# Sink scores as rows through memory, the last row of q spread by DMA, and LoRA products in two row groups

## The edit

`spread_q` and its selection matrix go. The 129th row of q is now the second row of each group of KE, and SyncE stores the four pieces in device memory and reads them back, broadcast to four partitions of QR. The sink scores are made before the LoRA factors instead of after them, as four rows of 512 in four column groups of TensorE; ScalarE copies them to SK, SyncE stores the four rows and reads them back element by element into the second columns of M2. The DVE copy into M2 goes, and the first maximum (`smax(0)`) waits for that read instead. The LoRA factors are made in two column groups, and `ct` multiplies them in two row groups. The last row of the scores uses one row of QR and KE instead of two.

```diff
+            sy.wait_ge(a_e2, 1)
+            sy.dma_start(qrow_d[:, :], KE[1:128:32, :]).then_inc(q_qrow, 16)
+            sy.wait_ge(q_qrow, 16)
+            sy.dma_start(QR[0:128:32, :],
+                         qrow_d.rearrange("(o n) s -> o (n s)", o=1).broadcast_to([4, S])
+                         ).then_inc(q_qr, 16)
+
+            sy.wait_ge(a_sk, 1)
+            sy.dma_start(sink_d[:, :], SK[0:128:32, :]).then_inc(q_srow, 16)
+            sy.wait_ge(q_srow, 16)
+            sy.dma_start(M2[:, :].rearrange("p (j k) -> p j k", k=2)[:, :, 1],
+                         sink_d.rearrange("n (j p) -> p (n j)", p=128),
+                         allow_slow_non_contiguous=True).then_inc(q_sk, 16)
...
-            def spread_q():
+            def sinks():
                 te.wait_ge(a_e2, 1)
-                te.wait_ge(q_sel, 16)
+                te.wait_ge(a_qk, 8)
+                te.wait_ge(q_k0, 32)
                 for n in range(4):
-                    ins = te.matmul(bank(n), SEL[:, n * 128:(n + 1) * 128], KE[:, :],
-                                    start=True, stop=True)
-                ins.then_inc(t_qr, 1)
-
-            def sinks():
-                te.wait_ge(a_lora, 1)
-                te.wait_ge(q_k0, 32)
-                for j in range(NT):
-                    te.matmul(PB[:, j:j + 1], QT[:, j * 128:(j + 1) * 128],
-                              K0M[:, :], start=True, stop=False)
-                    ins = te.matmul(PB[:, j:j + 1], QR[0:2, j * 128:(j + 1) * 128],
-                                    K0E[0:2, :], start=False, stop=True)
+                    te.matmul(PB[32 * n:32 * n + 32, 512:1024], K0M[:, :],
+                              QT[:, n * 512:(n + 1) * 512], start=True, stop=False,
+                              tile_position=(0, 32 * n))
+                for n in range(4):
+                    ins = te.matmul(PB[32 * n:32 * n + 32, 512:1024], K0E[32 * n:32 * n + 2, :],
+                                    KE[32 * n:32 * n + 2, :], start=False, stop=True,
+                                    tile_position=(32 * n, 32 * n))
                 ins.then_inc(t_sink, 1)
 
             def lora():
-                te.wait_ge(a_qr, 1)
+                te.wait_ge(a_sk, 1)
                 te.wait_ge(q_lora, 64)
+                for h in range(2):
+                    for n in range(2):
+                        te.matmul(PB[32 * n:32 * n + 32, h * 512:(h + 1) * 512], LDB[0:100, :],
+                                  DAB[0:100, h * 512:(h + 1) * 512], start=True, stop=True,
+                                  tile_position=(0, 32 * n))
                 for n in range(2):
-                    te.matmul(PB[0:4, n * 512:(n + 1) * 512], LDB[0:100, :],
-                              DAB[0:100, n * 512:(n + 1) * 512], start=True, stop=True)
...
             def scores(j):
                 if j == 0:
-                    te.wait_ge(v_sink, 1)
+                    te.wait_ge(a_lora, 1)
+                    te.wait_ge(q_qr, 16)
...
-                    ins = te.matmul(bank(n), QR[32 * n:32 * n + 2, j * 128:(j + 1) * 128],
-                                    KE[32 * n:32 * n + 2, :], start=False, stop=True,
+                    ins = te.matmul(bank(n), QR[32 * n:32 * n + 1, j * 128:(j + 1) * 128],
+                                    KE[32 * n:32 * n + 1, :], start=False, stop=True,
                                     tile_position=(32 * n, 0))
...
                 for n in range(2):
-                    ins = te.matmul(bank(6 + n), AB[0:4, c * 128:(c + 1) * 128],
-                                    UB[0:4, n * 512:(n + 1) * 512], start=True, stop=True)
+                    ins = te.matmul(bank(6 + n), AB[32 * n:32 * n + 4, c * 128:(c + 1) * 128],
+                                    UB[32 * n:32 * n + 4, :], start=True, stop=True,
+                                    tile_position=(32 * n, 0))
                 ins.then_inc(t_ct, 1)
...
-            spread_q()
+            sinks()
             vunit(21)
             vunit(22)
             lora()
             vunit(23)
             vunit(24)
-            sinks()
             vunit(25)
             ct(0)
             scores(0)
...
             def smax(j):
                 ve.wait_ge(t_s, j + 1)
+                if j == 0:
+                    ve.wait_ge(q_sk, 16)
                 ve.reduce_max(M2[:, 2 * j:2 * j + 1], bank(0, 4), axis=AX)
...
-            ve.wait_ge(t_sink, 1)
-            ve.tensor_copy(M2[:, :].rearrange("p (j k) -> p j k", k=2)[:, :, 1],
-                           PB[:, 0:NT]).then_inc(v_sink, 1)
             vevac(25)
             weff(0)
             smax(0)
```

More of the change, by code:

```diff
@@ L1 @@
 import numpy as np
-import ml_dtypes
 import concourse.bass as bass
@@ L39, in build_nc @@
     bvb_d = nc.dram_tensor("bvb", [128, D], F32, kind="ExternalInput")
-    k0m_d = nc.dram_tensor("k0m", [128, 1], F32, kind="ExternalInput")
-    k0e_d = nc.dram_tensor("k0e", [2, 1], F32, kind="ExternalInput")
+    k0m_d = nc.dram_tensor("k0m", [128, 32], F32, kind="ExternalInput")
+    k0e_d = nc.dram_tensor("k0e", [128, 32], F32, kind="ExternalInput")
     v0b_d = nc.dram_tensor("v0b", [128, D], F32, kind="ExternalInput")
@@ L46, in build_nc @@
     uaT_d = nc.dram_tensor("uaT", [50, D], F32, kind="ExternalInput")
-    ldT_d = nc.dram_tensor("ldT", [100, 4], F32, kind="ExternalInput")
-    lu_d = nc.dram_tensor("lu", [50, 4], F32, kind="ExternalInput")
-    sel_d = nc.dram_tensor("sel", [128, 512], BF16, kind="ExternalInput")
+    ldT_d = nc.dram_tensor("ldT", [100, 32], F32, kind="ExternalInput")
+    lu_d = nc.dram_tensor("lu", [50, 32], F32, kind="ExternalInput")
     out_d = nc.dram_tensor("out", [S, D], F32, kind="ExternalOutput")
+    qrow_d = nc.dram_tensor("qrow", [4, 512], BF16, kind="Internal")
+    sink_d = nc.dram_tensor("sink", [4, 512], F32, kind="Internal")
     xT_v = xT_d.rearrange("(c p) s -> p c s", p=128)
@@ L95, in build_nc @@
     AB = at("AB", D, BF16, region(D * 2))
[L96 to L99, removed]
+    UB = at("UB", 512, BF16, region(1024))
+    LDB = at("LDB", 32, BF16, region(64))
+    LUB = at("LUB", 32, BF16, region(64))
+    SK = at("SK", 512, F32, region(2048))
     WZ = at("WZ", 512, BF16, region(1024))
-    K0M = at("K0M", 1, BF16, region(32))
-    K0E = at("K0E", 1, BF16, region(32))
+    K0M = at("K0M", 32, BF16, region(64))
+    K0E = at("K0E", 32, BF16, region(64))
     BCOL = at("BCOL", 3, F32, region(32))
@@ L134, in build_nc @@
     q_xc = [sem(f"q_xc{i}") for i in range(6)]
-    q_bcol, q_bvb, q_v0b, q_bb, q_k0, q_sel = (
-        sem(n) for n in ("q_bcol", "q_bvb", "q_v0b", "q_bb", "q_k0", "q_sel"))
+    q_bcol, q_bvb, q_v0b, q_bb, q_k0, q_qrow, q_qr, q_srow, q_sk = (
+        sem(n) for n in ("q_bcol", "q_bvb", "q_v0b", "q_bb", "q_k0", "q_qrow", "q_qr",
+                                "q_srow", "q_sk"))
     q_lora, q_w = sem("q_lora"), sem("q_w")
@@ L141, in build_nc @@
     q_out = [sem(f"q_out{i}") for i in range(NS)]
-    t_qk, t_e2, t_qr, t_sink, t_v, t_s = (
-        sem(n) for n in ("t_qk", "t_e2", "t_qr", "t_sink", "t_v", "t_s"))
+    t_qk, t_e2, t_sink, t_v, t_s = (sem(n) for n in ("t_qk", "t_e2", "t_sink", "t_v", "t_s"))
     t_lora, t_ct, t_pv, t_ffn = (sem(n) for n in ("t_lora", "t_ct", "t_pv", "t_ffn"))
-    v_init, v_x0, v_wv, v_xc, v_v, v_sink, v_nm = (
-        sem(n) for n in ("v_init", "v_x0", "v_wv", "v_xc", "v_v", "v_sink", "v_nm"))
+    v_init, v_x0, v_wv, v_xc, v_v, v_nm = (
+        sem(n) for n in ("v_init", "v_x0", "v_wv", "v_xc", "v_v", "v_nm"))
     v_rl, v_y, v_ag1, v_weff, v_z, v_ag2 = (
         sem(n) for n in ("v_rl", "v_y", "v_ag1", "v_weff", "v_z", "v_ag2"))
-    a_wqk, a_wv, a_xc, a_qk, a_e2, a_qr, a_exp, a_ps = (
-        sem(n) for n in ("a_wqk", "a_wv", "a_xc", "a_qk", "a_e2", "a_qr", "a_exp", "a_ps"))
+    a_wqk, a_wv, a_xc, a_qk, a_e2, a_sk, a_exp, a_ps = (
+        sem(n) for n in ("a_wqk", "a_wv", "a_xc", "a_qk", "a_e2", "a_sk", "a_exp", "a_ps"))
     a_lora, a_ln1, a_r1, a_n1, a_x1b, a_ln2, a_r2, a_n2, a_out = (
@@ L191, in _ @@
             load_x(3, 1)
-            sy.dma_start(SEL[:, :], sel_d[:, :]).then_inc(q_sel, 16)
             sy.dma_start(V0B[:, :], v0b_d[:, :]).then_inc(q_v0b, 16)
@@ L339, in sinks @@
                 ins.then_inc(t_sink, 1)
             def lora():
-                te.wait_ge(a_qr, 1)
+                te.wait_ge(a_sk, 1)
                 te.wait_ge(q_lora, 64)
-                for n in range(2):
-                    te.matmul(PB[0:4, n * 512:(n + 1) * 512], LDB[0:100, :],
-                              DAB[0:100, n * 512:(n + 1) * 512], start=True, stop=True)
-                for n in range(2):
-                    ins = te.matmul(PB[0:4, (2 + n) * 512:(3 + n) * 512], LUB[0:50, :],
-                                    UAB[0:50, n * 512:(n + 1) * 512], start=True, stop=True)
+                for h in range(2):
[3 more added lines that the diff above has]
+                                  tile_position=(0, 32 * n))
@@ L350, in lora @@
```

(42 more changed lines are left out.)

## What the kernel has to compute

```python
x = L0_attn_x
q = einsum('bsd,pd->bsp', x, w_q) + b_q          # 129 columns
k = einsum('bsd,pd->bsp', x, w_k) + b_k
v = einsum('bsd,ed->bse', x, w_v) + b_v
k_full = concatenate([k_0, k], axis=1)
v_full = concatenate([v_0, v], axis=1)
attn = softmax(einsum('bqp,bkp->bqk', q, k_full))
x = layernorm(x + x + einsum('bqk,bkd->bqd', attn, v_full))
w2 = up_aux @ (lora_up @ (lora_down @ down_aux))  # rank 4
x = layernorm(x + einsum('bsi,oi->bso', x, W) + b + einsum('bsi,oi->bso', x, w2))
```

## Baseline

| what | value |
|---|---|
| time, median of 3 runs | 313.92 us (313.74 to 313.99) |
| span of the profiled execution, slowest core (core 2) | 312.1 us |
| spans of the 8 cores in it | 307.6 to 312.1 us |
| mean granted TensorE clock of core 2 | 0.946 |
| PE busy | 283.9 us (91%) |
| DVE busy | 184.8 us (59%) |
| ACT busy | 123.8 us (40%) |
| chain that ended last | PE 82%, DMA 7%, SPq 4%, DVE 2%, issue 2%, ACT 1% |

### One profiled run, no edit

One profiled execution on the slowest core, in us unless ns is written; L12 is line 12 of the kernel. 1 busy time (PEld: TensorE's weight loads), 2 busy tenths in 40 slices (PEclk: granted clock), 3 DMA queues, 4 the chain that ended last, 5 costly groups with the idle time before them and its releaser, 6 DMA issues.

```text
span 312.1 us, 4266 instructions; the slowest of 8 cores (307.6 to 312.1 us)
## 1 busy us (share of the span) xinstructions
PE 283.9 (91%) x1308; PEld 121.6 (39%) x1334; DVE 184.8 (59%) x308; ACT 123.8 (40%) x199; POOL 125.5 (40%) x90
## 2 busy tenths in 40 slices
PE   7543699999999999999999999999999999999980
PEld 3110244444444333334444444444444444444430
DVE  0222107521232787887797797787787787776572
ACT  2100622302230222344654654555555555552363
POOL 1000000093000124278845845844944944946340
PEclk9955599999997899999999999999999999999997
DMA  5999998079990135445357559557557555441333
GB/s 120 300 312 336 330 313 271 3 100 147 254 343 7 32 62 57 79 78 103 101 103 202 168 102 205 159 111 204 163 106 204 166 103 138 121 82 68 101 101 137
DMA packets 63846, 47.51 MB, mean 152 GB/s; under 512 B 51770, under 2 KB 52922, under 8 KB 63824
## 3 DMA queue, kind: packets, MB, share of 16 engines
q1 hardware_dynamic: 60928, 40.64, 49.4%
q0 software_dynamic: 2896, 6.60, 9.4%
HBM read 28.67 MB, written 8.39 MB: 119 GB/s over the span
## 4 chain that ended last, share of the span: by engine, by line
PE 82%; DMA 7%; SPq 4%; DVE 2%; issue 2%; ACT 1%; ACTq 0%; DVEq 0%
PE PB L382 36%; PE PB L281 18%; PE PB L395 15%; DMA BCOL<-bcols 6%; PE PB L358 5%; PE PB L361 2%; PE PB L272 2%; PE PB L274 2%; SPq L170 1%; PE PB L373 1%; SPq L165 1%; DMA x1t<-x1b 1%; SPq L167 1%; DVE M L482 1%; PE PB L316 1%
## 5 line engine op out<-in xcount | busy, mean ns | idle before, releaser
L382 PE MATMUL PB<-VH,pt 128*128 128x512 bf16 x500 | 112.8, 379 | 0.7 <-issue 0.2
L382 PEld LDWEIGHTS PB<-VH,pt 128*128 128x128 bf16 x512 | 48.8, 98 | 60.7 <-issue 4.0
L281 PE MATMUL PB<-WV,XT 128*128 128x512 bf16 x250 | 62.3, 404 | 9.8 <-ACT KT L619 7.0
L395 PE MATMUL PB<-WEFF,x1t 128*128 128x512 bf16 x251 | 57.3, 379 | 1.4 <-DMA x1t<-x1b 1.2
L738 POOL TENSOR_SCALAR ring<-ring,R,NM 128x1024 f32<-128x1024 f32 x16 | 19.2, 1198 | 70.0 <-ACT x1b L647 70.0
L476 DVE TENSOR_TENSOR VH<-PB,BVB 128x512 bf16<-128x512 f32 x32 | 21.4, 688 | 40.0 <-PE PB L281 39.0
L626 ACT ACTIVATE p<-PB,NM 128x2048 bf16<-128x2048 f32 x16 | 31.5, 1967 | 30.3 <-DVE NM L484 30.2
L281 PEld LDWEIGHTS PB<-WV,XT 128*128 128x128 bf16 x256 | 25.4, 102 | 45.0 <-issue 19.9
L741 POOL TENSOR_TENSOR ring<-ring,BB 128x1024 f32<-128x1024 f32 x16 | 37.7, 2356 | 2.4
L733 POOL TENSOR_TENSOR ring<-ring,VT 128x1024 f32<-128x1024 f32 x16 | 37.6, 2351 | 2.4
L482 DVE TENSOR_REDUCE M<-PB 128x1 f32<-128x2048 f32 x16 | 36.6, 2290 | 2.1 <-PE PB L361 2.1
(11 more groups left out here) (70 smaller groups left out, 193.3 us busy)
## 6 DMA issues: line engine op xcount, KB each, us to landing
out<-ring SPq DMA_DIRECT2D x15, 512.0 KB, 2.9
stg<-xT SPq DMA_DIRECT2D x6, 1024.0 KB, 17.0
stg<-wvT SPq DMA_DIRECT2D x4, 1024.0 KB, 18.2
ring<-x POOLq DMA_DIRECT2D x8, 512.0 KB, 21.2
ring<-x SPq DMA_DIRECT2D x8, 512.0 KB, 4.5
stga<-xT SPq DMA_DIRECT2D x4, 512.0 KB, 10.6
WEFF<-WT POOLq DMA_DIRECT2D x8, 256.0 KB, 10.9
WQS<-wqkT SPq DMA_DIRECT2D x4, 288.0 KB, 9.4
```

The costliest lines, as they stand in the source:

```text
L281: return te.matmul(bank(VBANK[u]), XT[:, c * S + t * 128:c * S + (t + 1) * 128], WV[:, c * D + n * 512:c * D + (n + 1) * 512], start=(c == ...
L382: ins = te.matmul(bank(4 + n), PT[i % 4][:, c * 128:(c + 1) * 128], VH[:, c * D + n * 512:c * D + (n + 1) * 512], start=(c == 0), stop=(c ...
L395: ins = te.matmul(bank(6 + n), X1T[i % 4][:, c * 128:(c + 1) * 128], WEFF[:, c * D + n * 512:c * D + (n + 1) * 512], start=(c == 0), stop= ...
```

## Timing with the edit

Run time went down by 2.6%.

The changed kernel takes 305.65 us (median of 4 runs, 305.06 to 306.06) beside 313.96 us of the kernel before: a ratio of 0.9742, 95% interval 0.9714 to 0.9771. The forecast was 307.4 us, range 304.0 to 312.0.

A forecast was written before the change was run, and what follows sets the result against it. TensorE was taken to bound the kernel around the change; savings of up to 9 us on core 2, less 1 to 3 us of waiting, with the slowest core deciding, gave about 6.5 us net: 307.4 us, range 304.0 to 312.0.

The forecast's parts named there:

- the sink stage: Sink products in core 2: 32 one-column matmuls, 3.31 us, become two rounds of four tiled matmuls; about 2.7 us won.
- the clock: Behind the one-column matmuls: granted clock 0.57 over 8 us costs about 3.4 us; full-width matmuls return most where it shows.
- The selection matmuls of q: Spread of q by selection matrices on TensorE, core 2: goes, 0.86 us.
- The LoRA products: Eight LoRA pairs of 0.53 us on TensorE: in two row groups each pair overlaps, about 0.25 us each, 2.0 us.
- the chain run through TensorE without a gap worth naming: Around the change: the waits run through TensorE's matmuls, so work taken from it there should reach the end.
- what the scatter takes back: VectorE's first maximum, due near 95 us, waits for sink scores landing at 94 to 98 us: 1 to 3 us lost.
- its own terms, 85 and 3 to 5 and 5 to 8: Sink transfers: rows exist near 85 us, store takes 3 to 5 us under load, four-byte scatter 5 to 8.
- 5.5 us less the wait: Cores without the slow clock gain about this; the slowest core decides, about 6.5 us net.
- The strongest counter-case: Scatter behind the loads lands at 107 us or later, VectorE and TensorE stand still, clock falls: 317 us; slower 0.13.

The follow-up runs named there:

- e2: Not a run: code name for the matmuls of the 129th columns of q and k; stretches are measured from the start of its first matmul.

## Review

### Why the forecast of a gain was right, and a little small

**The main cause is the sink stage.** With the one-column sink scores alone put back into the changed kernel it took 311.14 us instead of 305.65: 5.5 of the 8.3 us, of which up to 0.8 us is a wait for the q row that only this experiment has. One part is work: 32 one-column matmuls that held TensorE for 3.31 us became eight tiled ones of 512 columns in 0.65 us, 2.7 us less, as the forecast had it. The Trainium skill's page "TensorE: Matmul & The Clock Gate", section "Measured speedup vs the span model", has four row tiles 3.07 times as fast as one after another; here four full matmuls of the scores take 0.86 us and four row tiles 0.33 us, 2.6 times, so the trace agrees in kind.

**The other part is the clock.** Behind the one-column matmuls the kernel before shows the granted clock at its lower level, 1.2 GHz, for part of the time, though TensorE is not idle. Three of its cores between 92 and 106 us, one of each kind:

```profile
core 0: us, PE busy (x), PEclk, DMA share, GB/s
92.00:106.00 14.00, 14.00 (x82) 1.00 0.12 47
core 1: us, PE busy (x), PEclk, DMA share, GB/s
92.00:106.00 14.00, 14.00 (x64) 0.76 0.00 0
...
core 4: us, PE busy (x), PEclk, DMA share, GB/s
92.00:106.00 14.00, 13.95 (x75) 0.88 0.01 4
```

Four cores show 0.76, two 0.88 and two 1.00. Between two levels, 0.76 over 14 us means about 6.7 us at the lower one, and 0.88 about 3.4. By those groups the stretch from the start of `e2` (the matmuls of the 129th columns) to the first product with the values is 39.8, 38.2 and 36.6 us: the lower clock costs 3.2 us on the worst cores and nothing on two. That it comes from the form of the matmuls and not from TensorE time in that place was shown by 3.24 us of full-width matmuls put there: the clock stayed at 1.00 on all cores and the kernel took 308.54 us. The forecast put this at 3.4 us, on the cores that show it; that was right. The same page of the Trainium skill, section "HAM oscillation — how this bites in real kernels", speaks of idle gaps as what lets the clock fall; here it fell with TensorE booked as busy for 14.00 of 14.00 us.

**The smaller terms.** The selection matmuls of q took 0.86 us and are gone, and the first scores show no wait for the transfers that took their place. No run put this part back alone, but core 0 closes the sum: its clock did not fall before, its first maximum waits for nothing after, and its stretch from `e2` to the first product shrank by 4.3 us, which is 2.66 for the sink stage, 0.86 for the selection matmuls and 0.81 for the LoRA products (worked out next).

The LoRA products were forecast at 2.0 us, 0.25 us for each of eight pairs. A pair went from 0.53 to 0.32 us, so it saves 0.21, and the two factors save 0.18 us together. With one row group put back the kernel took 306.55 us, 0.9 more than the changed kernel. The traces place 0.9 us behind the first product and, on the average of the cores, 0.3 to 0.4 us ahead of it: about 1.3 us in all, so this term was too large. Besides the smaller saving of a pair, two things lower it. The third pair hides behind VectorE, through which the chain of the kernel before already turned once (core 2; start us, us, what):

```profile
110.16 2.29 DVE M L482
...
113.24 1.22 DVE WEFF L516
114.46 0.14 issue
114.60 0.59 PE PB L373 x2
```

The forecast overlooked this when it let the chain run through TensorE without a gap worth naming. And on most cores the wait for the sink scores takes the place of part of what is saved ahead of it: where VectorE does not wait for them, the factors and three of the first four pairs count in full, 0.8 us.

**The step that was mis-sized most: what the scatter takes back.** The forecast let the sink scores land at 94 to 98 us (its own terms, 85 and 3 to 5 and 5 to 8, give 93 to 98) and took 1 to 3 us of the gain back for VectorE's wait. They land at 96.1 us on the slowest core. That is inside the forecast by luck, since three terms were off and their errors cancel: the store was issued at 86.8 us and not near 85, as SyncE first waited for the store of the q row; the store took 5.6 us and not 3 to 5; and the scatter of 2,048 four-byte pieces took 3.6 us and not 5 to 8. But the wait cost next to nothing. VectorE stood still for it for 0.4 to 1.3 us on six of the cores, and with the two transfers left out the kernel took 305.70 us, the same as with them. The three cores that wait longest had begun `e2` 0.9 to 1.7 us ahead of the slowest core, so they had the time to spare; the slowest waits 0.5 us, and its stretch from `e2` to the first product is 0.3 us longer than without the transfers. A wait that was taken as too long and a LoRA term that was taken as too large err in opposite ways, so the forecast of the time came out nearer than its terms.

**The slowest core.** The forecast had cores without the slow clock gain 5.5 us less the wait, and let them set the end: 6.5 us net. Those two cores gained 4.1 to 4.3 us ahead of the first product and 0.9 to 1.0 us behind, 5.0 to 5.3 in all, so the wait took little from the 5.5. With the starts of `e2` as they were before and the durations of after, the slowest core would end at 304.7 us (core 2: 78.4 + 33.5 + 192.8), 7.4 us less than the 312.1 of before. The rest of the 8.6 us by which the slowest span shrank is that `e2` started 0.9 us earlier on the average of the cores (76.9 for 77.7). Ahead of that point the change drops the load of the selection matrix and makes two small loads larger, and nothing shows that either sets the start. In the four experiment kernels, all with these loads, `e2` started at 76.7 to 77.4 us on the average. Whether the 0.9 us are the change or the spread between executions stays open; one profile of each does not tell.

The strongest counter-case, a scatter that lands at 107 us or later behind the loads, did not happen: it was issued at 92.5 us, when the loads were nearly through.

### What to carry to other kernels

Price a stage of one-column matmuls by what stands behind it too: look at the granted clock of each core in the stretch that follows, since here the worst cores lost 3.2 us there, beside the stage's own 3.3 us. A chain of small transfers can take over work from a busy TensorE if its end falls before the consumer on the core that arrives last; count each store under load at what such a store shows, here 4.5 to 6.3 us, and count the transfers that the issuing engine must wait for first, here 2.0 us. Work saved ahead of a wait that something else ends, here the scatter or VectorE's maximum, comes back only in part, so a saving that is spread over a schedule should be summed stretch by stretch.

### What was not expected of the hardware

On the slowest core a 4 KB store and an 8 KB store from four partition rows, issued while the DMA engines were 0.98 busy, took 5.4 and 5.6 us, and the scatter into 2,048 four-byte places, issued as the load ended, 3.6 us. Over the eight cores of the changed kernel's profile the ranges are 5.4 to 6.3, 4.5 to 6.0 and 3.1 to 4.0 us. The transfer in many more pieces was the shorter one; whether that is the load at the time or the direction, a store against a read, no run separates.

And in the kernel before, the same program at the same stage lost the upper clock on six cores and kept it on two (1.00 for 0.76 and 0.88), with TensorE booked as busy for 13.78 us or more of 14.00; what decides between them was not tried.
